# Attention heads turned by VectorE in 32 by 32 blocks, and values weighed one quarter behind the scores

### What does this kernel compute?

```
x = x + layernorm(attention_mlp(layernorm(x)))          # L0_attn, one head of 256
xn = layer_norm(x, g1, b1)                              # L0_ffn, 16 heads of 16
q, k, v = split(xn @ Wq), split(xn @ Wk), split(xn @ Wv)
scores = einsum("bhqd,bhkd->bhqk", q, k) / sqrt(16)
attn = softmax(scores, axis=-1)
o = einsum("bhqk,bhkd->bhqd", attn, v)
x = x + merge(o) @ Wo
out = x + layernorm(x + top2_of_8_experts(layer_norm(x, g2, b2)))   # roughly, S = 1024, D = 256
```

### What does the change do?

Heads 0 to 13 (TURNED = 14) are no longer transposed by TensorE. VectorE turns `o_out` in its 32 by 32 blocks within SBUF into the new buffer `turned` and takes the reciprocals of the sums from it, and GpSimd multiplies. For the rows to land on the right partitions, the matmul that weighs a quarter u of the queries takes 32 queries of each of the four tiles instead of 128 consecutive ones. The bank turns then hold only tiles of maxima and the last two heads. Values are weighed one quarter behind the scores instead of two; the maxima of head j + 1 are transposed in quarter 0 of head j instead of quarter 1, and ScalarE's copies of them and of the weighed head stand behind key tile 1 instead of 3.

```diff
--- before.py
+++ after.py
@@ -197,7 +197,8 @@
         b1_col, b2_col = columns[:, 0:K], columns[:, K:K + M2]
         col = {n: columns[:, K * (u + 1) + M2:K * (u + 2) + M2] for u, n in enumerate(("g1", "b1", "g2", "b2"))}
         squares = sb("squares", [P, 2, D])
-        negated = flat(squares)[0:SHIFT_ROWS * TH, 0:2 * P].bitcast(F32R).rearrange("r (u p) -> r u p", u=2)
+        turned = flat(squares)[:, 0:2 * P].rearrange("p (u t r) -> p u t r", u=2, t=TH)
+        negated = flat(squares)[0:SHIFT_ROWS * TH, 2 * P:4 * P].bitcast(F32R).rearrange("r (u p) -> r u p", u=2)
         ssq = sb("ssq", [P, T, 2])
         ssq_floor = sb("ssq_floor", [P, T, 2])
         rnorm = sb("rnorm", [P, T, 2])
@@ -296,6 +297,7 @@
         st_ready, exp_done, pv_done = semaphore("st_ready"), semaphore("exp_done"), semaphore("pv_done")
         o_copied = semaphore("o_copied")
         inv_done = semaphore("inv_done")
+        head_turned, rows_divided = semaphore("head_turned"), semaphore("rows_divided")
         aoT_ready = semaphore("aoT_ready")
         aoT_hi, aoT_lo = semaphore("aoT_hi"), semaphore("aoT_lo")
         wo_ready, m_normed = semaphore("wo_ready"), semaphore("m_normed")
@@ -334,6 +336,7 @@
         ST, ST_BANKS, PV = 4, 3, 7
 
         DIRECT = 2
+        TURNED = NH - DIRECT
         WO_BANK, LAST_BANK = 2, ((1, 6, 2, 0), (5, 3, 1, 6))
         GATE_BANK, UP_BANK, DOWN_BANK, FINAL_BANK = 6, (7, 0, 1), (2, 4), (7, 0, 1, 4)
 
@@ -342,14 +345,12 @@
         def max_bank_turns():
             for j in range(2):
                 yield from (("tile", j, q) for q in range(TH))
-            for j in range(NH - 2):
-                yield from (("tile", j + 2, q) for q in range(TH))
-                if j > 0:
-                    yield "head", j - 1
-            yield from (("head", j) for j in range(NH - 3, NH))
+            for j in range(2, NH):
+                yield from (("tile", j, q) for q in range(TH))
+            yield from (("head", j) for j in range(TURNED, NH))
 
         STEP = {turn: n + 1 for n, turn in enumerate(max_bank_turns())}
-        LATE_BANK = {STEP["head", NH - 3]: 3, STEP["head", NH - 2]: 0, STEP["head", NH - 1]: 4}
+        LATE_BANK = {STEP["head", NH - 2]: 0, STEP["head", NH - 1]: 4}
 
         def max_bank(step):
             return LATE_BANK.get(step, 2 * ((step - 1) % 2))
@@ -507,14 +508,23 @@
                     pool.wait_ge(pv_done, 4 * (j - 1))
                 pool.tensor_copy(vh[:, j % 2, :, 0:DK], rows_v[:, :, DK * j:DK * j + DK]).then_inc(vh_ready, 1)
 
+            def divide_rows(j):
+                pool.wait_ge(inv_done, j + 1)
+                pool.tensor_tensor(o_rows[:, :, DK * j:DK * j + DK], turned[:, j % 2, :, 0:DK],
+                                   inv_sum[:, j % 2, :].unsqueeze(2).to_broadcast([P, TH, DK]), ALU.mult)\
+                    .then_inc(rows_divided, 1)
+
             pool.wait_ge(av_copied, T // 2)
             pool.wait_ge(prepared, 4)
             pool.memset(o_rows[:, :, D - DIRECT * DK:D], 0.0).then_inc(rows_zeroed, 1)
             for j in range(NH):
                 cut_shift(j)
+                if j >= 3:
+                    divide_rows(j - 3)
                 head_values(j)
                 if 3 <= j < 3 + TH:
                     ln_z.normalise(pool, j - 3, z[:, j - 3, :], tok[:, j - 3, :]).then_inc(z_done, 1)
+            divide_rows(TURNED - 1)
             late = slice(TH // 2, TH)
             pool.wait_ge(last_scaled, 2)
             pool.wait_ge(last_added, TH)
@@ -679,7 +689,7 @@
             def copy_o(j):
                 act.wait_ge(pv_done, 4 * (j + 1))
                 if j >= 2:
-                    act.wait_ge(max_ready, STEP["head", j - 2])
+                    act.wait_ge(head_turned, j - 1)
                 act.activation(o_out[:, j % 2, :], banks[:, PV, 0:QUARTER], ACT.Copy).then_inc(o_copied, 1)
 
             def attention_hi(k):
@@ -690,9 +700,9 @@
             for j in range(NH):
                 for kt in range(T):
                     exponential(j, kt)
-                    if kt == 3 and j + 1 < NH:
+                    if kt == 1 and j + 1 < NH:
                         copy_shift(j + 1)
-                    if kt == 3 and j > 0:
+                    if kt == 1 and j > 0:
                         copy_o(j - 1)
                     if (j, kt) in ((NH - 2, 4), (NH - 1, 1)):
                         attention_hi(j - (NH - 2))
@@ -915,19 +925,24 @@
                 dve.tensor_reduce(maxima[:, j % 2, q:q + 1], banks[:, max_bank(step):max_bank(step) + 2, :],
                                   AX.XY, ALU.max).then_inc(max_read, 1)
 
-            def divide_head(j):
-
+            def turn_head(j):
+                dve.wait_ge(o_copied, j + 1)
+                if j >= 2:
+                    dve.wait_ge(rows_divided, j - 1)
+                dve.transpose(turned[:, j % 2, :, :].rearrange("p t r -> p (t r)"), o_out[:, j % 2, :])\
+                    .then_inc(head_turned, 1)
+
+            def invert_turned(j):
+                dve.wait_ge(head_turned, j + 1)
+                if j >= 2:
+                    dve.wait_ge(rows_divided, j - 1)
+                dve.reciprocal(inv_sum[:, j % 2, :], turned[:, j % 2, :, DK]).then_inc(inv_done, 1)
+
+            def invert_sums(j):
                 step = STEP["head", j]
-                turned = banks[:, max_bank(step), 0:P].rearrange("p (u r) -> p u r", u=TH)
+                sums = banks[:, max_bank(step), 0:P].rearrange("p (u r) -> p u r", u=TH)[:, :, DK]
                 dve.wait_ge(max_ready, step)
-                if j >= NH - DIRECT:
-                    dve.reciprocal(inv_sum[:, j % 2, :], turned[:, :, DK]).then_inc(max_read, 1)
-                    return
-                dve.reciprocal(inv_sum[:, j % 2, :], turned[:, :, DK]).then_inc(inv_done, 1)
-                dve.wait_ge(inv_done, j + 1)
-                dve.tensor_tensor(o_rows[:, :, DK * j:DK * j + DK], turned[:, :, 0:DK],
-                                  inv_sum[:, j % 2, :].unsqueeze(2).to_broadcast([P, TH, DK]), ALU.mult)\
-                    .then_inc(max_read, 1)
+                dve.reciprocal(inv_sum[:, j % 2, :], sums).then_inc(max_read, 1)
 
             def attention_lo(k):
                 dve.wait_ge(aoT_hi, k + 1)
@@ -950,15 +965,17 @@
                 for q in range(TH):
                     tile_maximum(j + 2, q)
                 if j > 0:
-                    divide_head(j - 1)
+                    turn_head(j - 1)
+                    invert_turned(j - 1)
+            turn_head(TURNED - 1)
+            invert_turned(TURNED - 1)
             attention_lo(0)
-            divide_head(NH - 3)
             dve.wait_ge(z_done, TH)
             add_wo(0, 0)
             attention_lo(1)
             add_wo(0, 1)
             add_wo(1, 0)
-            divide_head(NH - 2)
+            invert_sums(NH - 2)
 
             def last_head_row(n, t):
                 dve.wait_ge(max_read, STEP["head", NH - DIRECT + n])
@@ -971,7 +988,7 @@
             add_wo(1, 1)
             for t in range(TH):
                 last_head_row(0, t)
-            divide_head(NH - 1)
+            invert_sums(NH - 1)
             for g, some in enumerate(own_pairs):
                 for t in some:
                     if t < 2:
@@ -1336,9 +1353,12 @@
                     pe.wait_ge(negated_done, min(j + 2, NH))
                     if j > 0:
                         pe.wait_ge(o_copied, j)
+                tile = probs[:, (T * j + s) % RING, :]
                 for u in range(4):
-                    mm = pe.matmul(banks[VW * u:VW * u + VW, PV, 0:QUARTER], vh[:, j % 2, key_tile(s), :],
-                                   probs[:, (T * j + s) % RING, QUARTER * u:QUARTER * u + QUARTER],
+                    part = tile[:, QUARTER * u:QUARTER * u + QUARTER]
+                    if j < TURNED:
+                        part = tile.rearrange("p (t u q) -> p u t q", t=TH, u=4)[:, u]
+                    mm = pe.matmul(banks[VW * u:VW * u + VW, PV, 0:QUARTER], vh[:, j % 2, key_tile(s), :], part,
                                    start=s == 0, stop=s == T - 1)
                 if s % 2 == 1:
                     mm.then_inc(pv_done, 1)
@@ -1397,24 +1417,27 @@
                     transposed_scores(j, 2 * i + 1)
                     if more:
                         max_tile(j + 2, i)
-                    for s in (2 * i - 4, 2 * i - 3):
+                    if (j, i) == (0, 1):
+                        transpose_maxima(1)
+                    for s in (2 * i - 2, 2 * i - 1):
                         if s >= 0:
                             weigh_values(j, s)
                         elif j > 0:
                             weigh_values(j - 1, T + s)
-                    if i == 1 and j + 1 < NH:
+                    if i == 0 and 0 < j < NH - 1:
                         transpose_maxima(j + 1)
-                    if i == 3 and j > 0:
+                    if i == 3 and j > TURNED:
                         transpose_head(j - 1)
```

(7 more changed lines are left out.)

### What does the profiler show before the change?

One profiled execution on the slowest core, in us unless ns is written; L12 is line 12 of the kernel. 1 busy time (PEld: TensorE's weight loads), 2 busy tenths in 40 slices (PEclk: granted clock), 3 DMA queues, 4 the chain that ended last, 5 costly groups with the idle time before them and its releaser, 6 DMA issues.

```text
span 310.1 us, 6348 instructions; the slowest of 8 cores (307.2 to 310.1 us)
## 1 busy us (share of the span) xinstructions
PE 289.3 (93%) x2477; PEld 219.1 (71%) x2477; DVE 203.9 (66%) x387; ACT 179.8 (58%) x353; POOL 77.5 (25%) x110
## 2 busy tenths in 40 slices
PE   7979969999999999999999999999999999989970
PEld 5867958998998998898865455555555556668970
DVE  4675645415417578579347888988988843756476
ACT  1527859719937617603520887887787787234540
POOL 3040400470393022514110122221011010211452
PEclk9997979999999999999999999999999999999996
DMA  6930064000000100000690355655655400000001
GB/s 172 285 122 0 1 227 134 14 2 0 0 2 0 36 0 0 3 1 2 81 120 4 41 69 67 78 70 63 79 70 65 61 4 2 1 0 2 0 2 68
DMA packets 11263, 15.11 MB, mean 49 GB/s; under 512 B 1889, under 2 KB 7137, under 8 KB 11234
## 3 DMA queue, kind: packets, MB, share of 16 engines
q1 hardware_dynamic: 11232, 14.70, 26.0%
q10 hardware_dynamic: 2, 0.00, 0.0%
HBM read 7.75 MB, written 0.52 MB: 27 GB/s over the span
## 4 chain that ended last, share of the span: by engine, by line
PE 70%; ACT 8%; DMA 7%; DVE 5%; issue 5%; SPq 3%; POOL 0%; ACTq 0%; POOLq 0%
PE banks L107 16%; PE banks L109 15%; PE banks L108 15%; DMA q_stack<-squares 7%; PE banks L1328 5%; PE banks L1245 4%; PE banks L1340 4%; ACT probs L669 3%; PE banks L1312 3%; SPq L386 3%; PE banks L1194 2%; ACT f L544 1%; PE banks L1200 1%; ACT squares L675 1%; PE banks L1093 1%
## 5 line engine op out<-in xcount | busy, mean ns | idle before, releaser
L915 DVE TENSOR_REDUCE maxima<-banks 128x1 f32<-128x1024 f32 x64 | 78.1, 1224 | 14.3 <-PE banks L1312 13.0
L669 ACT ACTIVATE probs<-banks 128x512 f32<-128x512 f32 x128 | 69.3, 595 | 23.6 <-PE banks L1328 23.6
L1340 PE MATMUL banks<-probs,vh 128*32 128x128 f32 x1024 | 41.0, 278 | 0.4 <-ACT o_out L683 0.4
L1340 PEld LDWEIGHTS banks<-probs,vh 128*32 128x32 f32 x1024 | 24.3, 109 | 21.2 <-issue 13.9
L740 DVE TENSOR_TENSOR wide_lo<-f,wide_hi 128x512 fp32r<-128x512 f32 x32 | 24.1, 760 | 22.6 <-ACT wide_hi L537 22.6
L1328 PE MATMUL banks<-q_stack,k_stack 50*128 50x512 f32 x128 | 32.8, 496 | 2.1 <-DMA q_stack<-squares 0.8
L1312 PE MATMUL banks<-k_stack,q_stack 48*128 48x512 f32 x128 | 27.9, 423 | 0.0
L544 ACT ACTIVATE f<-banks,columns 128x512 f32<-128x512 f32 x20 | 14.0, 698 | 22.3 <-PE banks L109 15.2
L1328 PEld LDWEIGHTS banks<-q_stack,k_stack 50*128 50x128 f32 x128 | 12.5, 183 | 13.9 <-DMA q_stack<-squares 4.7
L537 ACT ACTIVATE wide_hi<-f 128x512 fp32r<-128x512 f32 x32 | 20.2, 632 | 1.0
L1245 PE MATMUL banks<-wqk_hi 128*128 128x512 f32 x70 | 19.8, 413 | 0.0
(11 more groups left out here) (220 smaller groups left out, 683.7 us busy)
## 6 DMA issues: line engine op xcount, KB each, us to landing
q_stack<-queries SPq DMA_DIRECT2D x32, 96.0 KB, 3.1
k_stack<-own_keys SPq DMA_DIRECT2D x16, 96.0 KB, 3.4
k_stack<-other_keys SPq DMA_DIRECT2D x16, 96.0 KB, 3.7
x_in<-in_x SPq DMA_DIRECT2D x4, 256.0 KB, 4.8
w_raw<-in_W2T SPq DMA_DIRECT2D x1, 1024.0 KB, 8.2
w_raw<-in_W3T SPq DMA_DIRECT2D x1, 1024.0 KB, 10.6
xT_raw<-in_U SPq DMA_DIRECT2D x1, 1024.0 KB, 8.5
qk<-in_U SPq DMA_DIRECT2D x1, 1024.0 KB, 5.4
```

The source lines that it names most:

```text
L669: act.activation(probs[:, n % RING, :], banks[:, ST + n % ST_BANKS, :], ACT.Exp).then_inc(exp_done, 1)
L915: dve.tensor_reduce(maxima[:, j % 2, q:q + 1], banks[:, max_bank(step):max_bank(step) + 2, :], AX.XY, ALU.max).then_inc(max_read, 1)
L1340: mm = pe.matmul(banks[VW * u:VW * u + VW, PV, 0:QUARTER], vh[:, j % 2, key_tile(s), :], probs[:, (T * j + s) % RING, QUARTER * u:QUARTER ...
```

### How long did it take before?

| what | value |
|---|---|
| time, median of 3 runs | 311.99 us |
| the profiled execution's own time | 311.91 us |
| its span | 310.1 us |
| spans of the 8 cores | 307.2 to 310.1 us |
| granted TensorE clock | 0.974 to 0.98 |
| busy PE, DVE, ACT, POOL | 289.3, 203.9, 179.8, 77.5 us |
| head stage, 170 to 250 us, each 10 us: PE busy | 9.38 to 9.89 us |
| the same: DVE busy | 8.74 to 9.07 us |
| the same: ACT busy | 7.69 to 8.29 us |

### Did it help?

| | before | changed |
|---|---|---|
| time, median | 311.94 us (4 runs) | 305.14 us (4 runs, 304.68 to 305.89) |
| the profiled execution's own time | 311.91 us | 305.20 us |
| its span | 310.1 us | 303.4 us |
| one head, median distance of the transposed maxima | 5.85 us | 5.28 us |
| the head stage, median of 8 cores | 109.07 us | 102.41 us |

The account below looks back on a forecast made before the run. TensorE's order of work was taken to set the head stage, with VectorE and ScalarE close behind at roughly 5.3 us. A head falling from 5.84 to 5.45 us saves 5.1 us over 13 heads: 306.9, predicted 307.0 us, range 303.0 to 311.5.

Parts of the forecast that it names:

- The head's turn, 0.43 us: Head stage, 196.86 to 198.54: TensorE's transposition of the weighed head plus 0.30 us waiting for the shift's DMA should vanish.
- the bank turn: Head's first maxima no longer wait for the previous head's last ones; expected to give part of the other 0.4 us.
- the other 0.4 us: Rest of the 0.84 us extra per head, beyond the 0.43 us at the head's turn; part expected to go.
- The new wait for GpSimd's cut: End of quarter 0: maxima transposed 2.5 us after the last quarter's start, cut done at 2.55 us; 0.1 to 0.2 us lost.
- The sum: Head stage: 5.45 us a head instead of 5.84, 0.39 saved over 13 heads, 5.1 us in all.
- The floor of 5.3 us: Head stage: VectorE's maxima and ScalarE's exponentials, each with small operations, need roughly 5.3 us a head.
- The exchange on VectorE: VectorE, each head: a reciprocal and a multiplication give way to a block transposition and a reciprocal, about even.
- The way to the slower side: Block transposition well over 0.5 us, TensorE waiting 0.3 us a quarter for exponentials: head over 6.3, kernel about 318 us; slower 0.05.

### Why was the prediction right, and which of its steps were not?

The time before was 311.99 us, 307.0 us was forecast within 303.0 to 311.5, faster by over 2% with a chance of 0.34 and within 2% with 0.61; 305.14 us was measured, 2.2% faster. The direction and the range held; the bound of 2% was just passed, on the side given the lesser chance. What the forecast had was that TensorE's order of work sets a head, and where its extra time lies. What it had too small was the wait for the banks of the maxima, and it did not see that this wait and the one for the DMA cover each other.

**The main cause.** In the kernel before, each head's turn had two waits side by side, and either alone held a head at 5.6 to 5.85 us. The maxima had to go through ScalarE and a DMA to the next head's scores (3.13 us from their transposition to those scores), and the weighed head took a turn of the two pairs of banks of the maxima, so that the next maxima waited for VectorE (1.82 us from the last maxima's matmul to the next head's first, where quarters are otherwise 1.25 us apart). The order of the work moved alone took away the first and gained 0.15 us in the stage of 109.07 us. The turning on VectorE alone took away the second and gained 2.60 us. Both together gained 6.66 us. The gain is that of two waits that covered each other, not a sum of two parts.

The distances from the first scores of each quarter to those of the next show where it went (us, medians over the heads of the stage and the 8 cores of each profiled execution):

| kernel | quarter 0 | quarter 1 | quarter 2 | quarter 3, to the next head | head |
|---|---|---|---|---|---|
| before | 1.48 | 1.44 | 1.25 | 1.68 | 5.85 |
| order moved alone | 1.86 | 1.25 | 1.24 | 1.50 | 5.85 |
| turning on VectorE alone | 1.24 | 1.45 | 1.25 | 1.68 | 5.62 |
| changed, with a spare transposition on TensorE | 1.45 | 1.25 | 1.24 | 1.50 | 5.44 |
| changed | 1.55 | 1.25 | 1.24 | 1.25 | 5.28 |

The transposition of the maxima is worth 0.2 us, in quarter 1 with the old order and in quarter 0 with the new one. The rest of what lies above 1.25 us are the terms below.

**The head's turn, 0.43 us: right, but not as a gain of the earlier DMA.** The forecast let TensorE's transposition of the head, with the wait for the DMA behind it, fall out of the head. In the whole change it did, 1.68 us became 1.25 us. It takes both halves of the change: with the order moved alone the 0.18 us of waiting for the DMA vanished there and came back one instruction later, as a longer wait for the bank; with the turning alone the transposition went and the wait for the DMA filled its place.

**The term that was too small: the bank turn.** The forecast expected only part of the other 0.4 us from it, and its sum holds 0.11 us (5.84 less 0.43, plus the middle of the new wait, 0.15, to 5.45). In the kernel before, quarter 0 was 0.24 us longer by it (1.48 against 1.24 us with the turning alone), and that much fell out. Once the wait for the DMA in front of it was gone, it was 0.41 us: with the new order and a TensorE transposition that takes no bank turn a head took 5.44 us, against 5.85 us with the turn, 4.91 us in the stage, and quarter 0 took 1.45 us instead of 1.86 us.

**TensorE's transposition itself.** Adding one to each head of the changed kernel made its quarter 0.25 us longer, and as the maxima that GpSimd cuts were then waited for 0.10 us less, it cost 0.16 us a head and 1.60 us in the stage.

**The new wait for GpSimd's cut: right.** GpSimd cuts the maxima in two parts before TensorE transposes them, and with that transposition moved a quarter ahead 0.1 to 0.2 us of waiting was foretold. Its weight load stands idle for 0.30 us, where with the spare transposition ahead of it it stands idle for 0.20 us and the quarter is 0.10 us shorter: 0.10 us, the lower end.

**The sum.** 5.85 less 0.43 and 0.24, plus 0.10, is 5.28 us, as measured. Of the 0.17 us by which the forecast of 5.45 us was too high, 0.13 us are the bank turn and the rest is the wait for the cut.

**The floor of 5.3 us: right in size, wrong in cause for VectorE.** The forecast named VectorE and ScalarE, with roughly 5.3 us of work each. Heads do take 5.28 us. But 0.22 us more on VectorE in each head changed nothing (stage 102.37 against 102.41 us), and one more transposition on TensorE did: TensorE's order, four quarters of 1.24 us and some 0.3 us for the maxima, sets it. The exchange on VectorE was not quite even either, 0.48 us (block transposition and reciprocal) for 0.39 us, which had no effect for the same reason. No run added work to ScalarE; it idled 16.1 us ahead of its 128 exponentials in the changed kernel, 14.8 us of it until TensorE's scores, which speaks against it as the bound.

**The way to the slower side did not come up.** It wanted a block transposition of well over 0.5 us and 0.3 us of waiting in each quarter for the exponentials of the quarter before. The block transposition took 0.30 us, and three of the four quarters take 1.24 to 1.25 us.

**The size.** 5.45 us a head and 5.1 us in all were forecast. Over 12 heads the median core went from 70.2 to 63.9 us, 0.53 us a head and 6.3 us; some 0.3 us more fell at the two ends of the stage, which were not taken apart. The heads average 5.33 us rather than 5.28 because in one or two of them on each core the scores still waited for the DMA, with up to 0.93 us of idle time before their weight load. On the slowest core the maxima's DMAs were issued there right behind the loads of keys for a later head; that the loads are why they came late was not tested.

### What carries over to other kernels?

Where two waits end close together, the row that names the last one doesn't price it. Compute the distance between the same instruction of two stages along each chain (here 3.13 + 2.71 us by the DMA in the kernel before, 1.82 us by the banks), and expect of one cut alone only what the other chain leaves: 0.15 us and 2.60 us here, of 6.66 us for both. A small operation that takes a turn in a double-buffered ring costs the buffering besides its own duration: 0.41 us here, for a transposition that by itself cost 0.16 us. And an engine whose row looks closed may still be paced by its producer; adding a little work to it is a cheap test.

### What did the runs show of the hardware?

- VectorE's maximum over 128 by 1024 f32 from the banks is recorded with 1.22 us each in all kernels, but four in a row took 4.67 us when VectorE began them late and caught up, and 4.93 us when they came at TensorE's pace. So a closed row of such records can hide some 0.26 us of waiting, and four times the mean (4.88 us) overstates what VectorE needs.
- The way of the negated maxima, from the start of ScalarE's copy (212.10 us) over two DMAs of 4 KB to the scores that wait for them (214.92 us), took 2.8 us in the kernel with the turning alone, half of its head of 5.62 us.
- A granted clock of 0.83 instead of 1.00 in one stretch of 10 us behind the stage (270 to 280 us) went with 43.8 to 44.0 us there instead of 42.0 to 42.5 us, some 1.5 us, on single cores of either die. Split over two stretches (0.83 to 0.87 in one, 0.95 to 0.97 in the other) it went with as much. In the profiled executions of the six kernels it was 14 cores of 48; what sets it off is not shown.
